# A graph network kernel: dense edge matrices stored range by range, moved as blocks of 128 rows

### What is the reference?

```python
# N = 3125, D = 256; src, dst: 50000 edges
# layer 0
a_in  = segment_sum(feat_in[src]  * iw[:, None], dst, N)
a_out = segment_sum(feat_out[dst] * ow[:, None], src, N)
# layer 1, three times
msg = x[src] + edge_attr @ We[l].T + be[l]
agg = segment_sum(msg, dst, N) / max(deg, 1)
# layers 2 (twice) and 3: with self loops, norm = dinv[src] * dinv[dst]
out = segment_sum(h[src] * norm[:, None], dst, N) + b
# after each layer
x = layernorm(x + layer(x))
```

### Which lines change?

Both matrices are now laid out as the steps want them: range after range, inside a range row after row of the range's own width, so that one step's tile is one contiguous block; in `count_mat` five tiles share a block, in which each partition's five rows lie side by side. Each move takes 128 rows (the last three belong to the next tile or are not used) in one transfer. The number of a cell is worked out anew from `src` and `dst` on VectorE. Compute operations read only the first 125 partitions, as before.

```diff
+    LAST = RANGES[-1][1] * P
+    TILED = NT * 128
...
-    count_mat = nc.dram_tensor("count_mat", [N, N], F16, kind="Internal").ap()
+    count_mat = nc.dram_tensor("count_mat", [1, TILED * N], F16, kind="Internal").ap()
...
-        cells = [Q[0:P, s * 3 * COLS:(s + 1) * 3 * COLS] for s in range(3)]
+        cells = [Q[:, s * 3 * COLS:(s + 1) * 3 * COLS] for s in range(3)]
...
-        counts = [Q[0:P, q1 + s * COLS // 2:q1 + (s + 1) * COLS // 2].bitcast(F16) for s in range(4)]
+        counts = [Q[:, q1 + s * COLS // 2:q1 + (s + 1) * COLS // 2].bitcast(F16) for s in range(4)]
...
-        cell_v = cell_mat[0:N * N, :].rearrange("(t p d) c -> p t (d c)", p=P, d=N)
-        count_v = count_mat.rearrange("(t p) d -> p t d", p=P)
+        flat_cells = cell_mat.rearrange("a b -> (a b)")
+
+        def cell_block(r, t):
+
+            w = RANGES[r][1] * P
+            a = 3 * (r * N * COLS + t * P * w)
+            return flat_cells[a:a + 128 * 3 * w].rearrange("(p d) -> p d", p=128)
+
+        def count_block(r, j):
+
+            w = RANGES[r][1] * P
+            a = r * TILED * COLS + j * ROWS * 128 * w
+            return count_mat[0, a:a + ROWS * 128 * w].rearrange("(p t d) -> p t d", p=128, t=ROWS)
...
             def load_cells(n):
                 r, t = IN_STEPS[n]
-                c0, w = RANGES[r][0] * P, RANGES[r][1] * P
-                for lo, hi in ((0, K0), (K0, P)):
-                    sp.dma_start(cells[n % 3][lo:hi, 0:3 * w], cell_v[lo:hi, t, 3 * c0:3 * (c0 + w)]).then_inc(cells_in[n % 3], 16)
+                sp.dma_start(cells[n % 3][:, 0:3 * RANGES[r][1] * P], cell_block(r, t)).then_inc(cells_in[n % 3], 16)
...
                 sp.wait_ge(S["count_ready"], n + 1)
-                for lo, hi in ((0, K0), (K0, P)):
-                    sp.dma_start(count_v[lo:hi, t, c0:c0 + w], counts[n % 4][lo:hi, 0:w]).then_inc(count_stored[n % 4], 16)
+                sp.dma_start(count_block(r, t // ROWS)[:, t % ROWS], counts[n % 4][:, 0:RANGES[r][1] * P]).then_inc(count_stored[n % 4], 16)
...
             def load_counts(m, j):
                 r = STEPS[m][1]
-                c0, w = RANGES[r][0] * P, RANGES[r][1] * P
-                for lo, hi in ((0, K0), (K0, P)):
-                    sp.dma_start(slot(m, j)[lo:hi], count_v[lo:hi, j * ROWS:(j + 1) * ROWS, c0:c0 + w]).then_inc(load_in[j], 16)
+                sp.dma_start(slot(m, j), count_block(r, j)).then_inc(load_in[j], 16)
...
-            link(dve.scalar_tensor_tensor(out=cell_f, in0=src_f, scalar=float(N), in1=dst_c, op0=ALU.mult, op1=ALU.add))
+            link(dve.tensor_scalar(cell_less, dst_c, float(COLS), None, ALU.is_ge))
+            for r in range(2, NR - 1):
+                link(dve.scalar_tensor_tensor(out=cell_less, in0=dst_c, scalar=float(r * COLS), in1=cell_less, op0=ALU.is_ge, op1=ALU.add))
+            link(dve.tensor_scalar(dump, dst_c, float((NR - 1) * COLS), None, ALU.is_ge))
+            link(dve.tensor_tensor(cell_less, cell_less, dump, ALU.add))
+            link(dve.scalar_tensor_tensor(out=cell_less, in0=cell_less, scalar=float((N - 1) * COLS), in1=dst_c, op0=ALU.mult, op1=ALU.add))
+            link(dve.tensor_tensor(dump, dump, src_f, ALU.mult))
+            link(dve.scalar_tensor_tensor(out=cell_f, in0=src_f, scalar=float(COLS), in1=cell_less, op0=ALU.mult, op1=ALU.add))
+            link(dve.scalar_tensor_tensor(out=cell_f, in0=dump, scalar=float(LAST - COLS), in1=cell_f, op0=ALU.mult, op1=ALU.add))
```

More of the change, by code:

```diff
@@ L259, in slot @@
             w = RANGES[STEPS[m][1]][1] * P
-            return ring[0:P, j * ROWS * COLS // 2:(j + 1) * ROWS * COLS // 2].bitcast(F16)[:, 0:ROWS * w].rearrange("p (t n) -> p t n", t=ROWS)
+            return ring[:, j * ROWS * COLS // 2:(j + 1) * ROWS * COLS // 2].bitcast(F16)[:, 0:ROWS * w].rearrange("p (t n) -> p t n", t=ROWS)
         def wide_slot(n, w):
-            return ring[0:P, (n % 4) * 3 * COLS:(n % 4) * 3 * COLS + 3 * w]
+            return ring[:, (n % 4) * 3 * COLS:(n % 4) * 3 * COLS + 3 * w]
         names = ("rows_clear norm_in bias_in zeros zeroed edges_in x_in w_in raw_in masks mask_step iota_ready prep cell_ready cells_turned cells_out "
@@ L341, in _ @@
             sp.wait_ge(S["zeros"], 1)
-            flat = cell_mat.rearrange("a b -> (a b)")
             for j in range(3 * CELLS // SLAB):
-                sp.dma_start(flat[j * SLAB:(j + 1) * SLAB].rearrange("(p k a) -> p k a", p=128, k=REPEAT),
+                sp.dma_start(flat_cells[j * SLAB:(j + 1) * SLAB].rearrange("(p k a) -> p k a", p=128, k=REPEAT),
                              zero_block.unsqueeze(1).to_broadcast([128, REPEAT, ZERO])).then_inc(S["zeroed"], 16)
@@ L399, in _ @@
             for s in range(4):
-                sp.wait_ge(count_stored[s], 32 * len(range(s, NS, 4)))
+                sp.wait_ge(count_stored[s], 16 * len(range(s, NS, 4)))
             sp.wait_ge(S["out_mm"], len(GROUPS))
@@ L417, in load_wide @@
                 r, t = IN_STEPS[n % NS]
-                c0, w = RANGES[r][0] * P, RANGES[r][1] * P
-                for lo, hi in ((0, K0), (K0, P)):
-                    sp.dma_start(wide_slot(n, w)[lo:hi], cell_v[lo:hi, t, 3 * c0:3 * (c0 + w)]).then_inc(wide_in[n % 4], 16)
+                sp.dma_start(wide_slot(n, RANGES[r][1] * P), cell_block(r, t)).then_inc(wide_in[n % 4], 16)
             for r in range(2, NR):
@@ L454, in degrees @@
                 for j in range(PIECES):
-                    sp.wait_ge(load_in[j], 32)
+                    sp.wait_ge(load_in[j], 16)
                 for n in range(NS):
@@ L515, in _ @@
                 w = RANGES[r][1] * P
-                pool.wait_ge(cells_in[n % 3], 32 * (n // 3 + 1))
+                pool.wait_ge(cells_in[n % 3], 16 * (n // 3 + 1))
                 if n >= 4:
-                    pool.wait_ge(count_stored[n % 4], 32 * (n // 4))
+                    pool.wait_ge(count_stored[n % 4], 16 * (n // 4))
                     pool.wait_ge(S["step_done"], n - 3)
@@ L656, in _ @@
                 w = RANGES[r][1] * P
-                act.wait_ge(cells_in[n % 3], 32 * (n // 3 + 1))
+                act.wait_ge(cells_in[n % 3], 16 * (n // 3 + 1))
                 if n >= 3:
                     act.wait_ge(S["step_done"], n - 2)
-                act.activation(split[n % 3][:, 0, :, 0:w], cells[n % 3][:, 0:3 * w].rearrange("p (n c) -> p c n", c=3)[:, 1:3],
+                act.activation(split[n % 3][:, 0, :, 0:w], cells[n % 3][0:P, 0:3 * w].rearrange("p (n c) -> p c n", c=3)[:, 1:3],
                                ACT.Copy, scale=scale0[0:P, 1:2]).then_inc(S["hi_ready"], 1)
@@ L942, in in_part @@
                 pe.wait_ge(S["count_ready"], n + 1)
-                return pe.matmul(deg_acc[:, 0:w], ones16, counts[n % 4][:, 0:w], start=t == 0, stop=t == NT - 1, skip_group_check=True)
+                return pe.matmul(deg_acc[:, 0:w], ones16, counts[n % 4][0:P, 0:w], start=t == 0, stop=t == NT - 1, skip_group_check=True)
             def turns(n):
@@ L1029, in piece @@
                 if not wide:
-                    pe.wait_ge(load_in[j], 32 * (m + 1))
+                    pe.wait_ge(load_in[j], 16 * (m + 1))
                     if r == 0:
@@ L1036, in piece @@
                         n = NS + m * NT + t
-                        pe.wait_ge(wide_in[n % 4], 32 * (n // 4 + 1))
+                        pe.wait_ge(wide_in[n % 4], 16 * (n // 4 + 1))
                         for hh in range(2):
                             f = slice(hh * 128, (hh + 1) * 128)
-                            last = pe.matmul(a[:, hh, 0:w], source[:, t, f], wide_slot(n, w).rearrange("p (n c) -> p n c", c=3)[:, :, 0],
+                            last = pe.matmul(a[:, hh, 0:w], source[:, t, f], wide_slot(n, w)[0:P].rearrange("p (n c) -> p n c", c=3)[:, :, 0],
                                              start=t == 0, stop=t == NT - 1, skip_group_check=True)
@@ L1045, in piece @@
                             for c in range(2):
-                                last = pe.matmul(a[:, hh, 0:w], parts[:, c, t, f], slot(m, j)[:, i_, :],
+                                last = pe.matmul(a[:, hh, 0:w], parts[:, c, t, f], slot(m, j)[0:P, i_, :],
                                                  start=t == 0 and c == 0, stop=t == NT - 1 and c == 1, skip_group_check=True)
@@ L1138, in degrees @@
                     w = RANGES[r][1] * P
-                    pe.wait_ge(wide_in[n % 4], 32 * (n // 4 + 1))
+                    pe.wait_ge(wide_in[n % 4], 16 * (n // 4 + 1))
                     if t == 0 and r:
                         pe.wait_ge(S["deg_read"], NR + r)
-                    pe.matmul(deg_acc[:, 0:w], ones_wide, wide_slot(n, w).rearrange("p (n c) -> p n c", c=3)[:, :, 0],
+                    pe.matmul(deg_acc[:, 0:w], ones_wide, wide_slot(n, w)[0:P].rearrange("p (n c) -> p n c", c=3)[:, :, 0],
                               start=t == 0, stop=t == NT - 1, skip_group_check=True).then_inc(S["piece_used"], 1)
@@ L1394, in _ @@
                 dve.wait_ge(S["hi_ready"], n + 1)
```

(2 more changed lines are left out.)

### Where does the old version spend its time?

How to read it: one execution, slowest core, us unless ns; L and a number is a source line. 1 busy time by engine, 2 the same in 40 slices (tenths; PEclk the granted TensorE clock), 3 DMA queues, 4 the chain that set the end, 5 groups by cost and what they waited for, 6 DMA issues and landing times.

```text
span 3276.2 us, 37001 instructions
## 1 busy us (share of the span) xinstructions
PE 2563.7 (78%) x14593; PEld 1400.9 (43%) x14593; DVE 1677.4 (51%) x1848; ACT 1262.3 (39%) x2535; POOL 801.4 (24%) x611
## 2 busy tenths in 40 slices
PE   0551057777777777888888889998999999999896
PEld 0320023333333333444444434555565664555543
DVE  3441679999999995554555545112012324132313
ACT  0137057777777504666666523101001111121203
POOL 3000467777777731222222200000000000000000
PEclk9885579999999999999999999999999999999897
DMA  9999843333333317889888652644434326454362
GB/s 373 404 387 409 255 92 58 58 58 58 58 57 54 33 13 187 214 212 228 216 215 215 168 131 47 135 92 90 99 81 101 83 71 128 103 122 100 79 145 66
DMA packets 326008, 466.24 MB, mean 142 GB/s; under 512 B 106089, under 2 KB 261992, under 8 KB 325604
## 3 DMA queue, kind: packets, MB, share of 16 engines
q1 hardware_dynamic: 246445, 420.30, 47.5%
q0 software_dynamic: 57360, 0.92, 4.8%
q10 hardware_dynamic: 22023, 42.59, 4.0%
HBM read 313.97 MB, written 149.75 MB: 142 GB/s over the span
## 4 chain that ended last, share of the span: by engine, by line
PE 42%; DMA 19%; POOL 11%; SPq 11%; DVE 8%; issue 6%; ACT 3%; DVEq 0%; ACTq 0%; POOLq 0%
PE psum L1046 24%; POOL cell_mat L511 11%; PE psum L994 11%; DMA cell_mat<-ROW 10%; SPq L344 10%; DMA Q<-cell_mat 8%; PE psum L926 3%; DVE AR L1330 3%; DVE Q L1395 2%; ACT Q L660 2%; PE psum L1063 1%; DMA cell_mat<-SA 1%; PE psum L1073 1%; DVE ROW L1389 1%; ACT Q L651 1%
## 5 line engine op out<-in xcount | busy, mean ns | idle before, releaser
L1046 PE MATMUL psum<-FR 125*128 125x500 f16 (+1 forms) x4200 | 823.2, 355 | 20.8 <-DVE FR L1449 20.8
L511 POOL DMA_INDIRECT cell_mat<-ROW x391 | 618.8, 1582 | 538.4 <-DMA cell_mat<-SA 324.0
L896 PE MATMUL psum<-AR,Q 128*128 128x500 f16 (+1 forms) x2737 | 593.3, 356 | 183.8 <-DVE AR L1330 180.0
L1330 DVE TENSOR_SCALAR AR<-Q,ROW 128x3125 f16<-128x3125 f16 x391 | 721.4, 1901 | 7.5 <-PE psum L896 0.9
L1046 PEld LDWEIGHTS psum<-FR 125*128 125x128 f16 x4200 | 387.6, 98 | 429.9 <-issue 45.3
L896 PEld LDWEIGHTS psum<-AR,Q 128*128 128x128 f16 x2737 | 237.3, 98 | 455.8 <-DVE AR L1330 182.4
L1476 DVE SCALAR_TENSOR_TENSOR Q<-psum,small,ROW 128x1000 f32<-128x1000 f32 (+1 forms) x42 | 48.2, 1147 | 713.4 <-PE psum L1046 713.4
L1395 DVE SCALAR_TENSOR_TENSOR Q<-Q,small 125x1000 f16<-125x1000 f32 (+1 forms) x175 | 248.9, 1426 | 267.4 <-ACT Q L660 267.2
L660 ACT ACTIVATE Q<-Q,small 125x1000 f16<-125x1000 f32 (+1 forms) x175 | 262.3, 1499 | 121.5 <-DMA Q<-cell_mat 121.0
L940 PE MATMUL psum<-Q,FR 125*128 125x500 f16 (+1 forms) x1050 | 240.8, 368 | 73.1 <-DVE Q L1395 71.2
L994 PE MATMUL psum<-wl,Q 128*125 128x256 f32 (+1 forms) x1100 | 286.8, 401 | 5.7 <-ACT Q L717 3.0
(11 more groups left out here) (271 smaller groups left out, 2331.6 us busy)
## 6 DMA issues: line engine op xcount, KB each, us to landing
cell_mat<-SA SPq DMA_DIRECT2D x39, 3000.0 KB, 31.6
Q<-cell_mat SPq DMA_DIRECT2D x150, 703.1 KB
FR<-count_mat SPq DMA_DIRECT2D x180, 585.9 KB
AR<-cell_rows ACTq DMA_DIRECT2D x47, 640.0 KB, 4.1
count_mat<-Q SPq DMA_DIRECT2D x150, 117.2 KB
AR<-in_edge_attr SPq DMA_DIRECT2D x13, 960.0 KB, 4.8
Q<-in_edge_attr SPq DMA_DIRECT2D x48, 256.0 KB, 4.2
cell_mat<-ROW POOLq DMA_INDIRECT x391, 3.1
```

The lines of the kernel that those rows point to most:

```text
L511: pool.indirect_dma_start(out=cell_mat, out_offset=bass.IndirectOffsetOnAxis(ap=at[c % VALS][:, k:k + 1], axis=0), in_=vals[c % VALS][:, k ...
L896: last = pe.matmul(a, own_attr, onehot[t % 3][:, t0:t0 + nt], start=t == 0, stop=t == ET - 1, skip_group_check=True)
L1046: last = pe.matmul(a[:, hh, 0:w], parts[:, c, t, f], slot(m, j)[:, i_, :], start=t == 0 and c == 0, stop=t == NT - 1 and c == 1, skip_grou ...
L1330: dve.tensor_scalar(onehot[t % 3], iota16, dst_c[:, t:t + 1], None, ALU.is_equal).then_inc(S["onehot_ready"], 1)
```

### How long did it take before?

| what | value |
|---|---|
| median of 3 runs | 3275.62 us (3275.25 to 3277.7) |
| the profiled execution | 3277.98 us, span 3276.2 us |
| PE busy | 2563.7 us (78%) |
| DVE busy | 1677.4 us (51%) |
| ACT busy | 1262.3 us (39%) |
| POOL busy | 801.4 us (24%) |
| bytes moved by DMA | 466.24 MB in 326008 packets |
| loads of cells, full width, first 120 rows | 150 transfers of 703.1 KB |
| loads of cells, full width, last 5 rows | 150 transfers of 29.3 KB |
| loads of counts, full width, first 120 rows | 180 transfers of 585.9 KB |

### Faster or slower?

Run time went down by 1.5%.

| | before | after |
|---|---|---|
| median | 3276.66 us (3275.25 to 3277.95, 4 runs) | 3229.89 us (3224.97 to 3230.87, 4 runs) |
| profiled execution | 3277.98 us, span 3276.2 us | 3224.97 us, span 3223.1 us |
| last cell load issued | 1892.9 us | 1841.6 us |

The ratio is 0.985, 95% interval 0.9838 to 0.9863: faster by 46.8 us, where 3228 us was predicted. The profiled execution of after is the fastest of its four, so spans differ by 53.1 us.

The account below looks back on a forecast made before the run. The prediction took the sweep's cell loads, on the fullest DMA engine (3.96 us of a 4.03 us step), as the bound, PE's work close behind. 45 us from full steps plus 3 us from narrow ones: 3276 - 48 = 3228 us, range 3190 to 3266.

Parts of the forecast that it names:

- the prediction's sum: Whole kernel: 45 us from 150 full sweep steps and 3 us from 25 narrow ones, 3276 - 48 = 3228 us.
- The step that held: Sweep transfers: 120 and 5 rows dealt as 8 and 1 whole rows, fullest DMA engine 9 rows, 3.96 us a step.
- The step that failed: Sweep queue q1: about 0.44 us for each row with load and store, so 128 rows, 8 an engine, take 3.52 us.
- its whole 48 us: Sweep: 45 us from 150 full steps plus 3 us from 25 narrow ones, with rows 8 on each engine.
- PE's own work: Sweep: PE's work is about 3.4 us a step, 540.61 us over 150 full steps and 25 quarter-width ones.
- The forecast of 0.3 us for each full step: Sweep: about 0.3 us taken from each of 150 full steps, 45 us.
- The steps expected to be free: Graph passes: sooner count loads worth nothing; ten more small VectorE operations on edge indices beside the long zeroing: nothing counted.
- the counter-case of the prediction: Sweep rows already dealt evenly, 128 rows costing 14 us more, and sorted edges' adding writes colliding more: 3290 us; slower 0.08.

### Why the prediction's sum was right though one of its steps failed

**The cause of the gain.** It is the form of the transfers, not the layout. With 128 rows in one transfer and the old row-by-row layout kept, the kernel took 3228.7 us, the same as the changed kernel's 3229.9 us; with the new layout and the moves of the sweep split into 120 and 8 rows it took 3294.3 us, against 3276.7 us before the change. One transfer of 128 rows brings two things: the rows go evenly to 16 DMA engines where the 120 rows went to 15, and a packet of 6000 bytes takes 288 ns on average instead of 375 ns. Before, the cell loads of the sweep were the limit: they headed 39.3% of the chain between 1300 and 1800 us, 4.1% after. The 150 full steps of the sweep fell from 596.8 to 549.7 us, 0.31 us each, and the whole sweep from 649 to 598 us.

**The step that held: a split of 120 and 5 rows leaves the DMA engines unevenly filled.** The prediction took it that 120 rows go as 8 to each of 15 engines and 5 rows as 1 to each of five, so that the fullest has 9 of a mean of 7.8. The trace agrees: with a 120-row part, the commonest state of the queue is exactly 15 packets in flight (0.50 of the time before, 0.48 with 120 and 8), and with every other cut it is 16 or more (0.50 to 0.81). A mean queue share of 85.4% would be 98% on an engine with 9 of 7.8 rows. That estimate is rough, as packets overlap in the records, but the queue had indeed no room: in 500 us it had nothing in flight for 31 us, nearly all in five gaps of 5 to 7 us, one in each range; after the change it was 92 us. That uneven filling costs time by itself is shown where packets are nearly the same: in the new layout the 150 full steps took 608.7 us with 120 and 8 rows (380 ns a packet) and 584.5 us with 64 and 64 (386 ns). The Trainium skill, "DMA: Bandwidth & Descriptors", section "Why a DMA increments its semaphore by 16 and not by 1", states the rule: the number of engines is the largest one up to 16 that divides the sizes of the slowest dimensions, which makes 15 of 120 and 16 of 112 and of 128, on the lowest-numbered engines. The counts in flight agree with the number of engines; which ones they are no record shows.

**The step that failed: the price of a row.** The prediction carried 0.44 us for a row's load and store over to the new transfers, and so 3.52 us of work for each engine in a step, just under the new step. Measured are 71.7% of a step of 3.70 us, which is 2.65 us, or 0.33 us a row. A 6000-byte packet takes 288 ns on average instead of 375 ns, and 77% of them take the undisturbed 229 ns instead of 7%. What makes this difference is how the rows are cut into transfers, not how many an engine has and not where they lie in HBM (the rows of an engine are counted as in the prediction, whole rows dealt evenly):

- 112 and 16 rows, exactly 8 for each engine, new layout: 353 ns a packet, queue 87.7% full, 3262.2 us.
- 64 and 64 rows, exactly 8 for each engine: 386 ns, 93.0% full, 3289.8 us.
- 128 rows twice, each with half of the columns, new layout: 144 ns for 3000 bytes, queue 71.9% full, 3234.2 us.
- 128 rows once, old layout: 291 ns, 72.1% full, 3228.7 us.

Two other explanations of the shorter packets are out: contiguous blocks in HBM (the last of these runs) and fewer cell loads as such (the third). A third is out as well: the cuts by rows doubled the count stores too, but in the first loads of the sweep, before any count store, the same packets already take 381 ns with 112 and 16 rows, 421 ns with 64 and 64 and 430 ns with 120 and 8, against 251 ns in the changed kernel. A mechanism that fits: the Trainium skill, "DMA: Bandwidth & Descriptors", section "The descriptor swizzle", says that in a transfer to 128 partitions each engine serves the eight partitions behind one port of SBUF; the Trainium skill, "SBUF — State Buffer", section "Door 1: The DMA port swizzle", says that partitions 0 to 63 lie behind only half of the 16 ports, each worth 27.2 GB/s. The undisturbed packet, 6000 bytes in 229 ns, is 26.2 GB/s, and the half-and-half split, in which by that map 16 engines share 8 ports, has the slowest packets of all. No record in the trace names the port or the engine of a packet, so this mechanism is argued and not shown; shown is that cutting the same 128 rows into parts lengthens each packet.

**How much each is worth.** The 150 full steps of the profiled executions say it best, all in the new layout. From 120 and 8 rows (by the same count one engine idle and eight with 9 rows) to 64 and 64 (8 on each) they get 24 us shorter at nearly equal packets: that is put down to the dealing. From 64 and 64, and from 112 and 16, to one transfer of 128 they get another 35 and 21 us shorter at equal dealing: that is put down to the packets, less some 5 us for a second cell load, which is what cutting by columns cost these steps. The medians mix in the narrow steps, which took 46.3 us with one transfer, 57.3 us with 112 and 16 rows and 71.1 us with 64 and 64.

**Why the sum came out all the same: in part by luck.** The prediction put its whole 48 us down to the dealing, and with the rows dealt evenly but the packets still long the kernel took 3243.0 us (old layout, 112 and 13 rows), 3262.2 us (new layout, 112 and 16) and 3289.8 us (64 and 64), none of them near 3228 us. The shorter packets, which it did not foresee, brought the rest: the mean work of a DMA engine fell from 3.45 to 2.65 us a step, where the prediction had it rise from 3.44 to 3.52 us and only the fullest engine relieved, from 3.96 us. The step could not follow: at 3.70 us it is set by TensorE and what feeds it, with PE busy 90% between 1300 and 1800 us and its output bursts first in the chain (32.6%). PE's own work was taken as about 3.4 us a step (its working, 540.61 us over 156 steps, gives 3.46); measured after the change are 3.33 us (450.45 us over 135 steps), and the 42.7 us that its matmuls of L944 wait for VectorE are 0.32 us a step more. The forecast of 0.3 us for each full step met the measured 0.31 us because this bound of PE lay close to the one that the prediction had worked out for the queue.

**The steps expected to be free were free.** The six graph passes read counts in packets of 5000 instead of 1000 bytes, their DMA share went from 0.44 to 0.31, and they took the same time, 1327 against 1329 us, as PE is busy 94% there. The ten added VectorE operations show in its busy time (117.7 against 112.6 us in the first 353 us) and not in the start of the sweep, 1244.2 against 1244.8 us. Writing the sorted edges into one sixth of the matrix did not slow the adds: GpSimd waited 109.2 us for their landings, against 117.8 us before. So the counter-case of the prediction, rows already dealt evenly and more collisions of the adds, 3290 us, had both of its conditions wrong.

### What carries over to other kernels?

Look at the number of partitions of each transfer before its layout: move 128 rows even where 125 are wanted, in one transfer or cut along the free dimension; each of the cuts of the partitions tried here, even or uneven, was slower. Read a mean DMA share with the fullest engine in mind: at 85% the queue hardly ever ran dry here, and the mean duration of equal packets (375 against 229 ns undisturbed) showed that something was in their way where the share did not. When transfers stop being the limit, the gain ends at the next engine's own work, so take the forecast from that gap and not from the queue.

### What did the runs show of the hardware that was not expected?

The same 6000-byte packet took 229 ns undisturbed, and on average 288 ns with 128 rows in one transfer, 353 ns with 112 and 16, 380 ns with 120 and 8 and 386 ns with 64 and 64, for the same bytes from the same addresses. For the 1000-byte stores of counts the means are 46 ns with 128 rows and 63 to 67 ns with the three splits. A distance of 37500 bytes between rows in HBM, against contiguous blocks, made hardly any difference in each form (291 and 288 ns with 128 rows, 344 and 353 ns with 112 and the rest, 375 and 380 ns with 120 and the rest).

TensorE's granted clock was higher after the change. Windows from 1300 to 1800 us of the kernel before and after (columns as in rows 1):

```profile
1300.00:1800.00 500.00, 428.06 (x2684) 230.63 (x2683) 257.87 (x179) 317.35 (x253) 118.75 (x123) 0.96 0.86 217
```

```profile
1300.00:1800.00 500.00, 450.45 (x2926) 246.49 (x2925) 281.13 (x194) 342.22 (x278) 144.78 (x136) 0.99 0.72 240
```

The mean granted clock is 0.96 of full speed (2.4 GHz, the higher of its two levels) before and 0.99 after, and PE is busy 3.46 us a step before (428.06 us over 123.7 steps) and 3.33 us after. So 0.13 us of the 0.31 us that a step lost is shorter work of PE, for the same matmuls. Whether that is the clock alone, and what in the feed moved the clock, no run here isolates.
